# First half of a chunk's solve summed in PSUM and copied to SBUF by ScalarE

## What was changed

`solve` writes the sum of the first half into PSUM (the bank of the other window, or, in the last chunk, this window's own bank) instead of SBUF, and its next product reads it there. ScalarE copies that half to SBUF (`keep_half`) as soon as the product has read it; the transpose of u waits for this copy too, and VectorE's wait for `uh` becomes ScalarE's. ScalarE's block expansion of the second half of a window is narrower (24 columns for 56) and spread over four chunks, two head pairs each. Of VectorE's small jobs, the scaled state goes from chunk 3 to chunk 7, the maximum's scale and reciprocal go to the slot behind the maximum, and the product of `sq2` with a constant is done once for all pairs instead of once a pair.

```diff
@@ -315,6 +315,18 @@
 
     def bh(ap, n=DH):
         return ap.unsqueeze(2).broadcast_to((ap.shape[0], ap.shape[1], n))
+
+    def first_half(w, c):
+
+        bank = P_R[1 - w % 2] if c < 7 else P_R[w % 2]
+        return bank[:].rearrange("p (h t) -> p h t", h=NP)[:, :, 0:4]
+
+    def chunk_u(w, c):
+
+        if c < 7:
+            return s_u[:, (c % 2) * 64:(c % 2 + 1) * 64].rearrange("p (h t) -> p h t", h=NP)
+        b = w % 2
+        return s_uh[:, b * 512:(b + 1) * 512].rearrange("p (h t) -> p h t", h=NP)[:, :, 56:64]
 
 
     def sync(e):
@@ -894,6 +906,7 @@
 
         def turn_u(w, c):
 
+            e.wait_ge(*at("ua", (w, c)))
             e.wait_ge(*at("u", (w, c)))
             e.transpose(P_UT[0:64, 0:128], s_u[:, (c % 2) * 64:(c % 2 + 1) * 64], s_idf[:]
                         ).then_inc(*tick("utf", (w, c)))
@@ -936,8 +949,9 @@
 
             b, p = w % 2, w // 2
             r0 = b * 64
+            e.wait_ge(*at("uh", (w, 6)))
+            e.wait_ge(*at("ua", (w, 7)))
             e.wait_ge(*at("u", (w, 7)))
-            e.wait_ge(*at("uh", (w, 6)))
             for rnd, bank in ((0, P_UT), (1, P_SU)):
                 for n in range(4):
                     mm = e.transpose(bank[0:64, n * 128:(n + 1) * 128],
@@ -1199,6 +1213,12 @@
                    s_u[:, (c % 2) * 64:(c % 2 + 1) * 64].rearrange("p (h t) -> p h t", h=NP)
                    ).then_inc(*tick("uh", (w, c)))
 
+        def keep_half(w, c):
+
+            half = e.copy(chunk_u(w, c)[:, :, 0:4], first_half(w, c))
+            half._wait_ge(*at("ja", (w, c)))
+            half.then_inc(*tick("ua", (w, c)))
+
         def expand(w, half, hp0, hp1):
 
             b = w % 2
@@ -1206,8 +1226,8 @@
                 e.wait_ge(*at("lad%d" % b, w))
                 if w > 0:
                     e.wait_ge(*(at("rc", (w - 1, 7)) if half else at("rest", (w - 1, 3))))
-            ad = s_ad[:, b * 512:(b + 1) * 512].rearrange("p (c x t) -> p c x t", c=2, x=4)[:, half, :, 8:64]
-            bd = s_bd[:].rearrange("p (c x h t) -> p c x h t", c=2, x=4, h=NP)[:, half]
+            ad = s_ad[:, b * 512:(b + 1) * 512].rearrange("p (c x t) -> p c x t", c=2, x=4)[:, half, :, 8 + 32 * half:]
+            bd = s_bd[:].rearrange("p (c x h t) -> p c x h t", c=2, x=4, h=NP)[:, half, :, :, 32 * half:]
             for hp in range(hp0, hp1):
                 block = e.activation(out=bd[:, :, hp], in_=ad, func=AF.Copy, scale=s_hm[:, hp:hp + 1])
             if hp1 == NP:
@@ -1292,10 +1312,14 @@
             q = w // 2
             for c in range(NC):
                 slot = (w % 2) * 8 + c
+                if c >= 2 and c < 7:
+
+                    e.wait_ge(*at("uh", (w, c - 2)))
+                keep_half(w, c)
                 if c < 7:
                     evict_u(w, c)
-                    if c < 3:
-                        expand(w, 1, *((0, 3), (3, 6), (6, 8))[c])
+                    if c < 4:
+                        expand(w, 1, 2 * c, 2 * c + 2)
                     if c > 3 and w + 1 < NW:
                         expand(w + 1, 0, *((0, 3), (3, 6), (6, 8))[c - 4])
                 else:
@@ -1494,10 +1518,8 @@
             b = w % 2
             t3 = s_tx[:, b * 3072:(b + 1) * 3072].rearrange("p (h c x) -> p h c x", h=NP, c=NC)[:, :, c]
             r3 = P_R[b][:].rearrange("p (h t) -> p h t", h=NP)[:, :, c * 8:(c + 1) * 8]
-            if c < 7:
-                u3 = s_u[:, (c % 2) * 64:(c % 2 + 1) * 64].rearrange("p (h t) -> p h t", h=NP)
-            else:
-                u3 = s_uh[:, b * 512:(b + 1) * 512].rearrange("p (h t) -> p h t", h=NP)[:, :, 56:64]
+            u3 = chunk_u(w, c)
+            ua = first_half(w, c)
             p1 = s_p1[:].rearrange("p (h i j) -> p h i j", h=NP, i=4)
             p2 = s_p2[:].rearrange("p (h i j) -> p h i j", h=NP, i=4)
 
@@ -1518,14 +1540,15 @@
             d1 = own(first)
             e.tensor_tensor(p2[:, :, :, 0:4], sq4(t3, 16), row4(r3[:, :, 4:8]), ALU.mult
                             ).then_inc(*tick("rd", (w, c)))
-            first = e.tensor_reduce(out=u3[:, :, 0:4], in_=p1, axis=AX.X, op=ALU.add)
+            first = e.tensor_reduce(out=ua, in_=p1, axis=AX.X, op=ALU.add)
             first._wait_ge(*d1)
             d3 = own(first)
-            first = e.tensor_tensor(p2[:, :, :, 4:8], sq4(t3, 32), row4(u3[:, :, 0:4]), ALU.mult)
-            first._wait_ge(*d3)
-            d4 = own(first)
+
+            joined = e.tensor_tensor(p2[:, :, :, 4:8], sq4(t3, 32), row4(ua), ALU.mult)
+            joined._wait_ge(*d3)
+            joined.then_inc(*tick("ja", (w, c)))
             second = e.tensor_reduce(out=u3[:, :, 4:8], in_=p2, axis=AX.X, op=ALU.add)
-            second._wait_ge(*d4)
+            second._wait_ge(*at("ja", (w, c)))
             second.then_inc(*tick("u", (w, c)))
 
         def stats(lo, src, name, p):
@@ -1550,10 +1573,11 @@
                     shift(94, "frs", "fnm", p)
                 if slot == 5:
                     e.wait_ge(*at("xnf", p))
-                    d = own(e.tensor_reduce(out=s_sm[:, 96:128],
-                                            in_=s_xq[:].rearrange("p (a b) -> p a b", b=32), axis=AX.X,
-                                            op=ALU.max, apply_absolute_value=True))
-                    e.wait_ge(*d)
+                    e.tensor_reduce(out=s_sm[:, 96:128], in_=s_xq[:].rearrange("p (a b) -> p a b", b=32),
+                                    axis=AX.X, op=ALU.max, apply_absolute_value=True
+                                    ).then_inc(*tick("amx", p))
+                if slot == 6:
+                    e.wait_ge(*at("amx", p))
                     d = own(e.tensor_scalar(out=s_sm[:, 128:160], in0=s_sm[:, 96:128],
                                             scalar1=1.0 / FP6_MAX, scalar2=1e-30, op0=ALU.mult,
                                             op1=ALU.max))
@@ -1582,15 +1606,14 @@
                 b = p % 2
                 xr = s_xr[:, b * D:(b + 1) * D]
                 if slot == 1:
+                    if p == 0:
+                        e.wait_ge(*at("sq2", "all"))
+                        own(e.tensor_scalar_mul(s_sq2[:], s_sq2[:], 64.0 * EPS_RMS))
                     e.wait_ge(*at("ysq", (p, 1)))
                     d = own(e.tensor_reduce(out=s_sm[:, 0:16], in_=hd(s_ya[:]), axis=AX.X, op=ALU.add))
-                    if p == 0:
-                        e.wait_ge(*at("sq2", "all"))
-                    d2 = own(e.tensor_scalar_mul(s_sm[:, 192:208], s_sq2[:, p * H:(p + 1) * H],
-                                                 64.0 * EPS_RMS))
-                    e.wait_ge(*d2)
+                    e.wait_ge(*d)
                     e.scalar_tensor_tensor(out=s_sm[:, 16:32], in0=s_sm[:, 0:16], scalar=1.0 / DH,
-                                           in1=s_sm[:, 192:208], op0=ALU.mult, op1=ALU.add
+                                           in1=s_sq2[:, p * H:(p + 1) * H], op0=ALU.mult, op1=ALU.add
                                            ).then_inc(*tick("yss", p))
                 if slot == 2:
                     e.wait_ge(*at("yrs", p))
@@ -1622,7 +1645,7 @@
             q, b = w // 2, w % 2
             for c in range(NC):
                 solve(w, c)
-                if c == 3 and w + 1 < NW:
+                if c == 7 and w + 1 < NW:
                     gs = s_gend[:, w * 8:(w + 1) * 8].unsqueeze(2).broadcast_to((128, NP, DH))
                     s3 = s_s[:, b * 512:(b + 1) * 512].rearrange("p (h e) -> p h e", h=NP)
                     if w == 0:
```

More of the change, by code:

```diff
@@ L99 @@
     "vin", "ks", "qs", "rc", "utf", "rest", "ut0", "ut1", "su", "yq", "ctf", "wof", "xdf", "ff",
-    "ute", "uh", "xb0", "xb1", "utk0", "ysq", "yrs", "cte", "wor", "ors", "ao", "frs", "xnf", "xde", "ffr", "grs", "bo2",
-    "u", "rd", "sg", "utk1", "snew", "yss", "y0", "y1", "ctx", "ost", "onm", "fst", "fnm", "am", "mg", "xd",
+    "ute", "ua", "uh", "xb0", "xb1", "utk0", "ysq", "yrs", "cte", "wor", "ors", "ao", "frs", "xnf", "xde", "ffr", "grs", "bo2",
+    "u", "ja", "rd", "sg", "utk1", "snew", "yss", "y0", "y1", "ctx", "ost", "onm", "fst", "fnm", "am", "mg", "amx", "xd",
     "gst", "gnm",
```

## What the kernel has to compute

```python
x = x + layernorm(attn(layernorm(x)))       # (8, 2048, 1024), 16 heads of 64
x = x + layernorm(ffn(layernorm(x)))
# attn: a gated recurrence over 2048 steps, for each batch element and head
S = S * a_t
delta = (v_t - k_t @ S) * beta_t            # beta for each output feature
S = S + k_t[:, None] * delta[None, :]
y_t = q_t @ S
ctx = rmsnorm(y) * norm_w * silu(gate);  out = ctx @ Wo.T + bo
# ffn: x in blocks of 32 scaled by max|x| / 7.5, rounded to FP6; the same for W
out = xd @ wd.T + bias
```

## The kernel as it stood

| | before |
|---|---|
| median of 3 runs | 1784.54 us (1782.25 to 1800.38) |
| the profiled execution's own time | 1779.04 us |
| its span on the slowest core | 1777.4 us (cores 1764.5 to 1777.4 us) |
| busy: PE, DVE, ACT, POOL | 1299.8, 1062.3, 760.0, 988.9 us |
| from 940 to 1080 us (140 us): PE, DVE, ACT, POOL | 112.47, 94.42, 56.76, 95.48 us |
| granted TensorE clock there | 0.50 |
| chain that ended last, by engine | PE 48%, DVE 28%, issue 9%, POOL 5%, ACT 4%, DMA 3% |

### One profiled run, no edit

One profiled execution on the slowest core, in us unless ns is written; L12 is line 12 of the kernel. 1 busy time (PEld: TensorE's weight loads), 2 busy tenths in 40 slices (PEclk: granted clock), 3 DMA queues, 4 the chain that ended last, 5 costly groups with the idle time before them and its releaser, 6 DMA issues.

```text
span 1777.4 us, 31537 instructions; the slowest of 8 cores (1764.5 to 1777.4 us)
## 1 busy us (share of the span) xinstructions
PE 1299.8 (73%) x9792; PEld 696.6 (39%) x9792; DVE 1062.3 (60%) x2450; ACT 760.0 (43%) x1803; POOL 988.9 (56%) x882
## 2 busy tenths in 40 slices
PE   0479888889892457677777788777876877878753
PEld 0144444444441334434444444344443443444421
DVE  1236676765440365666767766667677666676652
ACT  0155656565661333343434433434344444443432
POOL 6123546463235485485675765956757659567412
PEclk9799999999995555555565555555555555555566
DMA  9934545343438784726447446464384464643000
GB/s 153 186 110 128 180 129 181 128 169 113 161 137 179 186 169 92 160 68 141 110 96 176 107 100 157 93 143 111 88 183 107 102 153 100 140 110 81 25 24 24
DMA packets 184683, 222.24 MB, mean 125 GB/s; under 512 B 86819, under 2 KB 107587, under 8 KB 184522
## 3 DMA queue, kind: packets, MB, share of 16 engines
q1 hardware_dynamic: 176570, 207.61, 46.7%
q0 software_dynamic: 7952, 12.62, 4.7%
HBM read 168.49 MB, written 63.96 MB: 131 GB/s over the span
## 4 chain that ended last, share of the span: by engine, by line
PE 48%; DVE 28%; issue 9%; POOL 5%; ACT 4%; DMA 3%; SPq 2%; another core or an unknown queue 1%; DVEq 0%; POOLq 0%; ACTq 0%
PE bank L727 10%; DVE p_ L1524 8%; PE bank L908 8%; PE bank L983 7%; PE bank L955 3%; PE bank L943 3%; PE bank L898 3%; DVE p_ L1515 3%; PE bank L872 3%; DMA w_v<-Wv 3%; DVE u_ L1527 2%; DVE p_ L1519 2%; DVE u_ L1521 2%; PE bank L965 2%; PE bank L888 2%
## 5 line engine op out<-in xcount | busy, mean ns | idle before, releaser
L1194 ACT COPY utc<-bank 64x128 f32<-64x128 f32 x224 | 57.7, 258 | 533.2 <-PE bank L898 532.9
L908 PE MATMUL bank<-bd,utc 64*64 64x64 f32 (+3 forms) x1280 | 193.3, 395 | 93.0 <-DVE p_ L1519 55.9
L1515 DVE TENSOR_TENSOR p_<-tx_,bank 128x128 f32<-128x128 f32 x256 | 72.6, 284 | 274.6 <-PE bank L908 193.5
L1212 ACT ACTIVATE bd<-ad,hm 128x224 f32<-128x224 f32 x512 | 211.1, 473 | 38.9 <-DMA sqk<-qm_ 38.9
L898 PE MATMUL bank<-idf,u_ 128*64 128x128 f32 x224 | 88.5, 395 | 173.1 <-DVE u_ L1527 172.4
L908 PEld LDWEIGHTS bank<-bd,utc 128*64 128x64 f32 (+1 forms) x1280 | 100.9, 201 | 217.1 <-issue 215.2
L1524 DVE TENSOR_TENSOR p_<-tx_,u_ 128x128 f32<-128x128 f32 x224 | 168.8, 753 | 7.7
L557 POOL TENSOR_TENSOR kd_<-kh_,gneg_ 128x1024 f32<-128x1024 bf16 x16 | 30.4, 1901 | 250.1 <-PE bank L753 194.3
L653 POOL TENSOR_TENSOR pd<-are,tx_ 128x512 f32<-128x512 f32 (+2 forms) x96 | 154.5, 1610 | 0.0
L983 PE MATMUL bank<-wo_,ct 128*128 128x512 bf16 x256 | 140.4, 606 | 2.3 <-ACT ct L1258 1.4
L983 PE MATMUL bank<-wf_,ct 128*128 128x512 bf16 x256 | 127.7, 599 | 19.4 <-ACT ct L1283 19.4
(11 more groups left out here) (194 smaller groups left out, 3187.6 us busy)
## 6 DMA issues: line engine op xcount, KB each, us to landing
are<-sdc SPq DMA_DIRECT2D x64, 1024.0 KB, 14.0
x_<-x SPq DMA_DIRECT2D x16, 512.0 KB, 6.4
sk<-k_ SPq DMA_DIRECT2D x16, 512.0 KB, 6.3
skt<-kt_ SPq DMA_DIRECT2D x16, 512.0 KB, 2.9
sqt<-qt_ SPq DMA_DIRECT2D x16, 512.0 KB, 3.6
sa<-am_ SPq DMA_DIRECT2D x16, 512.0 KB, 4.1
sqk<-qm_ SPq DMA_DIRECT2D x16, 512.0 KB, 5.4
lkt<-skt SPq DMA_DIRECT2D x32, 256.0 KB, 13.8
```

Source lines behind the costliest of these rows:

```text
L908: mm = e.matmul(r[h2 * 64:(h2 + 1) * 64, :, lo * 8:hi * 8], s_utc[0:k1, u0 + h2 * 64:u0 + (h2 + 1) * 64], bd[:, h2, :, (lo - 1) * 8:(hi - ...
L1212: block = e.activation(out=bd[:, :, hp], in_=ad, func=AF.Copy, scale=s_hm[:, hp:hp + 1])
L1515: first = e.tensor_tensor(p1, sq4(t3, 0), row4(r3[:, :, 0:4]), ALU.mult)
```

## Measured

Faster: a run takes 4.7% less time than it did.

The changed kernel takes 1699.83 us (median of 5 runs) against 1783.85 us before: ratio 0.9529, 95% interval 0.9494 to 0.9564, or 84 us less.

The account below looks back on a forecast made before the run. The recurrence stage's chain of waits through every chunk bounds its 16 pairs, about 71 us each. Gains of 8 us a pair, less 1 and 2.5, were netted as 4.4, 70 us in all: 1714 us, range 1665 to 1758.

Parts of the forecast that it names:

- The step waits for GpSimd: Recurrence stage, fourth solve step: two SBUF operands make VectorE and GpSimd exclude each other; 798 ns, about 285 with PSUM.
- 5.4 us a pair of that lies on the chain: Fourth solve step: the PSUM half sum removes some 7.2 us a pair, about three quarters on the chain of waits.
- ScalarE's copy, for which the transpose waits too, costs 1 us a pair: Transpose of u: the copy should hide beside the second sum, except behind a long ScalarE copy; 1 us taken off.
- The narrower expansions: ScalarE's block expansions: narrower ones help the half sum's copy avoid waiting behind a long copy; no separate size given.
- Moving the scaled state brings 2.0 us: VectorE's scaled state, 932 ns twice a pair, moves to a window's close, where VectorE waits for transposes; 2.0 us gained.
- the other small steps 0.6 us a pair: VectorE's small jobs: the product with sq2 done once for all and the split maximum give some 0.6 us.
- TensorE's fillers take back 2.5 us: TensorE between transposes: dense matmuls still fill it, so 2.5 us is taken off the gain per pair.
- The way to lose: ScalarE's queue delays the copy over 0.6 us in nearly all 14 turned chunks, about 1805 us; slower at 0.04.

## Review

### Why the prediction was right, and where two of its terms were not

The time fell from 1783.85 to 1699.83 us; 1714 us was forecast, with a range of 1665 to 1758. The direction and the mechanism held. The sum held too, partly by luck: two of its terms were off in opposite ways, and it has no term for the clock, which gave part of the gain. (As written, 5.4 + 2.0 + 0.6 less 1 and 2.5 is 4.5 us a pair, not 4.4: 1712 us.)

The main cause of the gain is that VectorE holds up the chain from one chunk to the next less, and it has two halves of about equal size. The first: the fourth solve step read two SBUF operands and waited for the GpSimd operation that was running; with the half sum in PSUM it fell from 798 to 287 ns. This part alone took the kernel from 1781.16 to 1740.1 us. The second: small VectorE work left the chain. All parts of the change but the PSUM operand took it to 1738.73 us, with the step still at 861 ns. The largest piece of this half is the scaled state: put back into chunk 3 of the changed kernel, it cost 26 us.

*The step waits for GpSimd.* The prediction read this from one place in the timeline where the two operations ended together. That was right: with GpSimd's operations cut short in the kernel before, and both operands still in SBUF, the step took 292 ns and a pair 64.7 us for 71.3. The Trainium skill, page "SBUF — State Buffer", section "Who interferes with whom", states that a VectorE instruction with two SBUF inputs contends with a GpSimd instruction that reads SBUF, that the one issued later blocks until the other finishes, and that on trn2 a `tensor_reduce` never contends. This trace agrees: 798 ns for the product, 278 ns for the reduction beside it.

*5.4 us a pair of that lies on the chain.* About right, as far as two runs together can tell. The half sum alone brought 3.0 us a pair (71.3 to 68.3), with ScalarE's copy already paid; removing the transpose's wait for the copy brought 2.3 us more at equal clock (66.8 to 64.5 us, measured in the whole changed kernel). Their sum is 5.3 us.

*ScalarE's copy, for which the transpose waits too, costs 1 us a pair.* This term was too small: it costs 2.3 us at equal clock, and in a run whose transpose did not wait for the copy (and turned zeros for that half) the whole kernel took 1654.93 us, 45 us less, part of it through the clock. The prediction named the right mechanism, a long copy ahead of it in ScalarE's order, but looked at one such place. In the changed kernel the copy ends after VectorE's second sum in four of the 14 chunks of a pair whose u is turned by itself, by 0.92, 0.47, 1.80 and 0.35 us. The worst is where ScalarE's 1.01 us copy itself waits for transposes that TensorE issues after the chunk's take-off. The narrower expansions, which the prediction counted as a help, matter little: with the wide ones back the ratio to the kernel before is 0.955 for 0.9529, and the intervals overlap.

*Moving the scaled state brings 2.0 us, the other small steps 0.6 us a pair.* The state was about right: 26 us is 1.6 us a pair. Together the parts other than the PSUM operand brought 3.2 us a pair alone (71.3 to 68.1) for 2.6 counted; how the remaining 1.6 us divide was not tried.

*TensorE's fillers take back 2.5 us.* No run takes the fillers out, so this term was not measured by itself. The two halves alone bring 3.0 and 3.2 us a pair, together 5.2 (71.3 to 66.1), so about 1 us is lost where they meet, whatever its cause; as a term for that, 2.5 us was too large. This error had the other sign than that of ScalarE's copy, and the two nearly cancelled, by luck.

*The clock.* The prediction has no term for it. In pairs at a granted clock of 0.50 the time fell from 71.3 us (30 pairs, 71.2 to 71.4) to 66.8 us (27 pairs, 66.6 to 67.3): 4.5 us, which is what the terms add up to. In the median of all pairs it fell by 5.2 us; the 0.7 us between the two, 11 us in 16 pairs, came with the higher clock and are most of the 14 us by which the kernel is faster than forecast.

*The way to lose*, the copy over 0.6 us late in nearly all of those 14 chunks, did not come: in ten it ends 0.23 us before the second sum.

### What to carry to other kernels

When an operation's mean is far above that of a neighbour of the same size, look at its longest instances beside the other engines' timelines. If they all end a constant time after another engine's operation ends, the wait is inside the operation; here it was 0.15 us in the median of 125 instances, and the profile's table of waits listed none of them. Moving one of the two SBUF operands to PSUM removed this wait (798 to 287 ns), and the sum that makes the operand could be written there directly. If another in-order engine then brings the value back, go through its program slot by slot, for what stands ahead of the copy and what that waits for: here the copy was late in four chunks of 14, and its price was 2.3 us a pair.

### What the hardware showed that was not expected

The exclusion did not vanish, it moved. With the half sum in PSUM alone, other VectorE operations with two SBUF inputs grew: in two pairs the scaled state, still in chunk 3, took 1220 ns for 932, and the residual sum into `xr` 1966 ns for 1332 without the PSUM operand (1980 ns in the changed kernel). The first line is from the kernel with all parts but the half sum, the second from the one with the half sum alone:

```profile
L1616 DVE TENSOR_TENSOR xr<-xr,yb 128x1024 f32<-128x1024 f32 x2 | 2.7, 1332 | 0.0
L1639 DVE TENSOR_TENSOR xr<-xr,yb 128x1024 f32<-128x1024 f32 x2 | 3.9, 1966 | 0.8 <-ACT yb L1296 0.8
```

It looks like the same wait. Over the whole stage the scaled states above 750 ns (30 of 31 in the kernel before, 20 of 31 with the half sum alone) all started inside a GpSimd operation and ended 0.55 us after its end in the median. The time from GpSimd's end grows with the operation, 0.15 us at 128x128, 0.55 at 128x512 and 1.08 at 128x1024, and each is 0.13 to 0.14 us below the length that the same operation has when it waits for nothing (0.29, 0.68 and 1.21 us); so the operation seems to begin and then stand until GpSimd is done. In chunk 7 of the changed kernel the scaled state takes 1464 ns, and of the chain of the whole span it has 2.1 us where it had 27.6 before, since VectorE waits for transposes there (5.0 us in two pairs).

TensorE's granted clock rose in part of the pairs once the chain was shorter (mean of the pairs from the fourth on: 0.524 before, 0.559 after). Stretches of one core (core 4) of the changed kernel: us from and to, length, busy us of PE, PEld, DVE, ACT, POOL, granted clock, DMA share, GB/s:

```profile
959.90:1026.70 66.80, 56.56 (x440) 30.68 (x439) 43.73 (x112) 30.11 (x97) 49.71 (x48) 0.50 0.56 131
1218.60:1280.30 61.70, 45.42 (x442) 23.89 (x440) 42.49 (x113) 29.94 (x97) 48.32 (x47) 0.70 0.62 142
...
1160.00:1180.00 20.00, 13.74 (x87) 6.52 (x85) 15.57 (x42) 12.64 (x41) 15.01 (x16) 0.53 0.85 205
1180.00:1200.00 20.00, 14.35 (x190) 8.62 (x189) 15.07 (x38) 7.55 (x28) 13.27 (x10) 0.93 0.68 159
```

The first two are pairs with the same instructions: the first ran at the 1.2 GHz level throughout, the second partly at 2.4 GHz and was 5.1 us shorter. The last two show a rise: TensorE was busy 13.74 of 20 us at 0.53, and then had 0.93. What raises the clock in one pair and not in another was not tried. In the kernel before, all pairs from the fourth on took 70.0 to 72.1 us on all cores, at clocks of 0.50 to 0.55; after, 61.4 to 67.3 us, at 0.50 to 0.70. A part of the gain came through the clock; the slowest core of the profiled execution had no pair above 0.58.
